# Self-attention and the last stage of a decoder as one stage, with the tail's pieces inside the attention's steps

## The chip, the core and the metric

The kernel runs on one core of a Trainium2 chip. A core has a matrix engine (TensorE, PE in the rows; its weight loads are shown apart as PEld), three engines for everything else (VectorE or DVE, ScalarE or ACT, GpSimd or POOL), SyncE (SP), which here issues the transfers, and 16 DMA engines. Every engine runs its own queue of instructions in order and waits on semaphores that the other engines raise. TensorE writes into PSUM banks (128 rows of 512 fp32 words), which VectorE and ScalarE read.

The metric is the device time of one execution in microseconds (us). The kernel before took 1593.73 us, the median of three runs (1583.15, 1593.73 and 1594.35).

## The reference, cut to what matters

The kernel computes a decoder of two layers over x, 16 sequences of 256 tokens of width 128. The first three sublayers (a selective scan, a cross-attention, a routed feed-forward) stay as they are. The change concerns the last three:

```python
x = layernorm(x + self_attn(x))           # 16 heads of 8, rope, causal softmax, output projection
x = layernorm(x + cross_attn(x, ctx))     # layernorm, one head of 128 over 64 context tokens, output projection
x = layernorm(x + ffn(x))

def act_quant(x):                         # in bitlinear(x, w): act_quant(x) @ ternary(w).T
    scale = 127.0 / clip(max(abs(x), axis=-1), 1e-05)
    return clip(round(x * scale), -128.0, 127.0) / scale

def ffn(x):                               # 128 -> 512 -> 128
    gate = silu(bitlinear(x, w_gate))
    up = bitlinear(x, w_up)
    return bitlinear(gate * up, w_down)
```

## The kernel before, in words

The program is a chain of stages, each a block with one queue per engine: `mb` (scan), `xa` (first cross-attention), `ff` (routed feed-forward), `sa` (self-attention, `attn_stage`, line 1665 on) and `tl` (the tail, `tail_stage`, line 2180 on: second cross-attention, quantised feed-forward, three layernorms). `sa` writes its output to DRAM and `tl` loads it from there. What depends on the context and weights alone (`Ahead`: folded keys `kk`, their constants `c0`, folded values `vo`, the ternary weights `wt`) is worked out inside the `ff` stage and kept in SBUF.

**Self-attention.** A unit is one sequence of 256 tokens (two tiles of 128), so there are 16 units. All engines walk through the same list `STEPS` of pairs (i, c), i from -2 to 19 and c from 0 to 7; a step belongs to one pair of heads. I number the steps 8 (i + 2) + c: step 16 is the first with maxima, 143 the last, and 163 the last of all with work, the norm of unit 15. In step (i, c) TensorE computes the scores of unit i for a first time, for their row maxima (`maxima`, into the banks `mps`, three of them, `MR = 3`), VectorE takes the maxima of the pair's two heads (`top_of`, the reduction in line 2001, one for each bank), and, one unit behind, TensorE computes the scores a second time, transposed and with the maximum taken off (`scores`, two banks `sps`), ScalarE takes the exponential (`weights`, line 1928), and in every other step TensorE multiplies by the values (`values`, bank `ops`). Each unit's other work is spread over the steps and uses two further banks, `ba` and `bb`, in a fixed rotation: at c = 0 the input is turned, at 1 the negated maxima, at 2 the queries, keys and values are projected and VectorE adds their bias (line 2029), at 3 and 4 the keys are turned and copied by VectorE (line 2034), at 4 and 5 the outputs are turned and divided, at 5 and 6 the queries are turned, at 6 and 7 the attention's output is turned and projected. At c = 0 and 1 VectorE also adds the residual and takes its statistics, at 2 GpSimd takes the inverse root (line 2165 ends it), at 3 ScalarE writes the norm (`normalise`, line 1959). The seven banks `mps`, `sps`, `ba` and `bb` plus `ops` fill the eight banks of PSUM. GpSimd prepares queries and keys (rope, split in bf16 parts).

**The tail.** A unit is two sequences, 512 tokens in four tiles, so there are 8 units. A loop over v works on four units at once, one in each part of its work, and most buffers are double. PSUM banks are set aside by purpose: two for the gates `gps`, two for `ups`, `tps` for bf16 transposes, `dps`, `sps`, `ops`. For one unit: turn the tokens (L2301), copy them (L2392), scores against the 64 context tokens (L2308), statistics, softmax (L2501 to L2511, exponential L2396, product L2650), turn the weights (L2316, L2401), values (L2320), residual, norm, row maxima, round (GpSimd L2644 adds 1.5 * 2^23, VectorE L2551 subtracts it and writes bf16), turn in bf16 (L2328). Then, for each tile: gate and up (L2336, L2337), Silu on ScalarE (L2420), the gated product on VectorE (L2558), its row maximum (L2561), growth and rounding (ScalarE L2426, GpSimd L2657, which writes bf16), turn in bf16 (L2347), copy (L2432), down (L2356), residual (L2575), statistics, root, norm (L2439).

## Time and profile before

| | us |
|---|---|
| median of three runs | 1593.73 |
| the profiled execution | 1581.66 |
| its span, first to last instruction | 1579.7 |
| self-attention, within the span | about 998 to 1361 |
| tail, within the span | about 1362 to 1579.7 |

Busy shares over the span: TensorE 77%, VectorE 68%, ScalarE 57%, GpSimd 59%. These are averages over stages with different limits, so they say little by themselves: the stretch 998 to 1361 has TensorE busy 318.85 us of 363.00, and 1362 to 1579.7 has it busy 109.40 us of 217.70. A granted clock (PEclk) of 1.00 is TensorE's upper level, 2.4 GHz, and 0.50 its lower one, 1.2 GHz. A row of the timeline gives the start, the duration, the engine, the line, the operation and the tiles (out<-in); "x4" is the number of instructions that it puts together, and square brackets give the idle time of that engine ahead of them with what ended it.

### The profile page before, as it was taken

To read this page: it belongs to the slowest core of one execution; us is meant where nothing else is said; L and a number is where in the kernel's file an instruction comes from. 1 tells how busy PE (TensorE), PEld (TensorE's weight loads), DVE (VectorE), ACT (ScalarE), POOL (GpSimd) and SP (SyncE) were. 2 spreads that over 40 slices of the span, in tenths; PEclk is the share of its full clock that TensorE was granted. 3 is DMA by queue.
4 is the path that set the end of the run, shared out by engine and by line. 5 is a ranking of instruction groups with operands and counts; after the bars stand their busy time and mean duration, and the time that the engine had idled before them with its cause. 6 is when DMAs were issued, how large, how long until landed. Compare 5 with 4: busy or idle time off the path is not lost. (4 is left out here: it accounts for less than half of the span.)

```text
span 1579.7 us, 22671 instructions
## 1 busy us (share of the span) xinstructions
PE 1216.5 (77%) x7378; PEld 695.5 (44%) x7378; DVE 1068.9 (68%) x2024; ACT 906.2 (57%) x1510; POOL 939.2 (59%) x1011
## 2 busy tenths in 40 slices
PE   4789889889887589999834776289999998456652
PEld 2234434434442335666632776145555554334421
DVE  1699999999989445667642565266767665258862
ACT  3686686687684146555502665046666667256663
POOL 1688998998988303444427245476666661146664
PEclk9699999999999899999967999589999999655555
DMA  4121231231220200000072300100000000100000
GB/s 140 63 94 41 94 108 45 90 103 48 86 94 20 84 16 7 11 10 11 1 219 71 82 26 24 40 11 12 15 16 15 12 9 10 40 14 21 14 14 20
DMA packets 60450, 73.11 MB, mean 46 GB/s; under 512 B 7216, under 2 KB 48880, under 8 KB 59952
## 3 DMA queue, kind: packets, MB, share of 16 engines
q1 hardware_dynamic: 56880, 65.03, 13.0%
q0 software_dynamic: 2304, 4.79, 0.8%
q10 hardware_dynamic: 1152, 1.85, 0.3%
q8 instruction: 61, 1.00, 0.3%
q14 instruction: 53, 0.43, 0.1%
HBM read 57.62 MB, written 14.04 MB: 45 GB/s over the span
## 5 line engine op out<-in xcount | busy, mean ns | idle before, releaser
L656 POOL TENSOR_TENSOR mb_g<-mb_h,mb_crep 128x1024 f32<-128x1024 f32 x128 | 300.4, 2361 | 57.5 <-DVE mb_h L587 48.7
L587 DVE TENSOR_TENSOR_SCAN mb_h<-mb_dA,mb_dBx 128x1024 f32<-128x1024 f32 x128 | 291.5, 2277 | 9.2 <-issue 8.6
L350 PE MATMUL mb_yps<-mb_g,mb_ident 128*128 128x512 f32 x512 | 250.0, 612 | 28.2 <-POOL mb_g L656 28.2
L580 DVE TENSOR_TENSOR mb_dBx<-mb_du,mb_dBx 128x1024 f32<-128x1024 f32 x128 | 155.0, 1211 | 40.9 <-POOL mb_du L688 31.5
L460 ACT ACTIVATE mb_dA<-mb_dl,mb_a_neg 128x510 f32<-128x510 f32 x256 | 166.4, 710 | 24.1 <-DVE mb_h L587 23.9
L2001 DVE TENSOR_REDUCE sa_mx<-sa_mps 128x3 f32<-128x384 f32 x256 | 130.5, 552 | 55.0 <-PE sa_mps L1811 52.6
L1928 ACT ACTIVATE sa_p<-sa_sps 128x384 f32<-128x384 f32 x256 | 112.2, 493 | 94.8 <-PE sa_sps L1827 93.1
L350 PEld LDWEIGHTS mb_yps<-mb_g,mb_ident 128*128 128x128 f32 x512 | 97.4, 194 | 122.7 <-issue 69.7
L1060 POOL TENSOR_TENSOR xa_e<-xa_e,xa_rc 128x1024 f32<-128x1024 f32 x32 | 60.9, 1902 | 135.0 <-DVE xa_rc L1021 135.0
L337 PE MATMUL mb_dBx<-mb_bc,mb_sel 128*128 128x512 bf16 x256 | 79.2, 393 | 11.2 <-DVE mb_h L587 11.0
L1018 DVE TENSOR_REDUCE xa_sm<-xa_e 128x16 f32<-128x1024 f32 x32 | 39.0, 1220 | 63.3 <-ACT xa_e L962 63.3
L2657 POOL TENSOR_SCALAR tl_hq<-tl_hr 128x512 bf16<-128x512 f32 x32 | 61.5, 1921 | 18.2 <-ACT tl_hr L2426 16.2
L855 PE MATMUL xa_sps<-xa_kall,xa_xT 128*128 128x512 f32 x128 | 64.8, 631 | 7.1 <-ACT xa_xT L939 7.1
L370 PE MATMUL mb_wk<-mb_xnT,mb_w_tap 128*128 128x512 f32 x128 | 63.8, 625 | 1.8 <-ACT mb_xz L472 0.9
L890 PE MATMUL xa_ops<-xa_vp,xa_pT 128*128 128x128 f32 x512 | 62.4, 276 | 1.7 <-ACT xa_pT L957 1.1
L337 PEld LDWEIGHTS mb_dBx<-mb_bc,mb_sel 128*128 128x128 bf16 x256 | 23.9, 100 | 84.0 <-issue 52.8
L890 PEld LDWEIGHTS xa_ops<-xa_vp,xa_pT 128*128 128x128 f32 x512 | 59.6, 192 | 2.1 <-ACT xa_pT L957 1.3
L2347 PE MATMUL tl_tps<-tl_identb,tl_hq 128*128 128x128 bf16 x128 | 16.6, 311 | 56.4 <-POOL tl_hq L2657 56.4
L957 ACT ACTIVATE xa_pT<-xa_tp 128x1024 f32<-128x1024 f32 x32 | 32.7, 1023 | 42.7 <-PE xa_tp L869 42.7
L1425 PE MATMUL ff_hps<-ff_xsT,ff_w1t 128*128 128x128 f32 x320 | 44.6, 286 | 14.6 <-DVE ff_hb L1578 14.6
L472 ACT ACTIVATE mb_xz<-mb_wk,mb_conv_b 128x512 f32<-128x512 f32 x16 | 11.0, 687 | 74.0 <-PE mb_wk L370 74.0
L1811 PE MATMUL sa_mps<-sa_mask_q,sa_identb 128*128 128x256 bf16 x256 | 51.6, 284 | 0.0
(407 smaller groups left out, 2994.2 us busy)
## 6 DMA issues: line engine op xcount, KB each, us to landing
mb_crep<-mb_c_rows SPq DMA_DIRECT2D x64, 512.0 KB, 3.9
ff_w<-ff_w_w SPq DMA_DIRECT2D x2, 2048.0 KB, 10.6
x_sorted<-ff_xs SPq DMA_DIRECT2D x1, 2640.0 KB, 12.6
ff_xs<-x_sorted SPq DMA_DIRECT2D x10, 264.0 KB, 5.1
mb_xt<-x SPq DMA_DIRECT2D x8, 256.0 KB, 4.1
x<-mb_xo SPq DMA_DIRECT2D x8, 256.0 KB, 2.3
xa_xt<-x SPq DMA_DIRECT2D x16, 128.0 KB, 2.1
sa_xt<-x SPq DMA_DIRECT2D x16, 128.0 KB, 2.1
```

The lines of the kernel that those rows point to most:

```text
L337: m = pe.matmul(dBx[S % RP][:, e, :], sel[:, 2 * i + e, :], bc[u % 2][:], start=True, stop=True)
L350: m = pe.matmul(yps[:], ident[:], g[S % R][:, e, :], start=False, stop=(i == Q - 1 and e == 1))
L370: m = pe.matmul(wk[:], w_tap[:, c, j * P:(j + 1) * P], xnT[:, :, c:c + T], start=(c == 0), stop=(c == DC - 1))
L460: a = A(dA[S % R][:, e, :, 1:], dl[j][:, :, 1:], ACT.Exp, scale=a_neg[:, j, 2 * i + e:2 * i + e + 1])
L580: V.tensor_tensor(dBx[S % RP][:], du[j][:].unsqueeze(1).broadcast_to([P, 2, N]), dBx[S % RP][:], ALU.mult).then_inc(dBx_done, 1)
L587: V.tensor_tensor_scan(h[S % R][:].rearrange("p e n -> p (e n)"), dA[S % R][:].rearrange("p e b t -> p (e b t)"), dBx[S % RP][:].rearrange ...
L656: G.tensor_tensor(g[S % R][:], h[S % R][:], crep[:, 2 * i:2 * i + 2, :], ALU.mult).then_inc(g_done, 1)
L855: m = pe.matmul(sps[q][:, c, :], xT[u % 2][:, q * P:(q + 1) * P], kall[:, u, 8 * c:8 * c + 8, :], start=True, stop=True)
L890: m = pe.matmul(ops[:, q * D:(q + 1) * D], pT[i % PR][:, a, :], vp[u % VR][:, a, :], start=(a == 0), stop=(a == PAIRS - 1))
L1928: A(p[q % 2][:, h % 4, :], sps[h % 2][:, 0:3 * P], ACT.Exp).then_inc(exp_done, 1)
L2001: V.tensor_reduce(mx[:, h, :], mps[(NH * u + h) % MR][:, 0:3 * P].rearrange("p (b k) -> p b k", k=P), axis=AX.X, op=ALU.max).then_inc(max_ ...
L2657: G.tensor_scalar(hq[k][:, t, :], hr[k][:, t, :], ROUND, 127.0, ALU.subtract, ALU.min).then_inc(hq_done, 1)
```

## The change

`attn_stage` and `tail_stage` become one `joint_stage`. The attention's steps stay, with two banks for the maxima (`MR = 2`) in place of three, and the bank that this gives back, `tb`, is the one bank through which all of the tail's matmuls and turns go. The tail's work for unit u is cut into pieces. The piece with the number `at` runs in step 52 + 16 u + at (`due`), so a new tail unit starts every 16 steps, which is every two attention units, and one tail unit is spread over 28 steps. `STEPS` grows to hold the tail of the last units (i up to 23). A TensorE piece (`tail_bank`) first waits until the bank's reader of the piece before it is done. In the last tail unit alone, when the maxima are over, the gates rotate through three banks: `tb` and the two of `mps`.

Inside the tail's work: the attention's norm writes into SBUF (`x4`, two buffers), so that the trip through DRAM goes; each tile's gate and up have 256 columns each in the one bank and come in two halves, so that a unit has eight gates; Silu becomes a Tanh (both halves of a sum are put together as (tanh + 1) * gate, times up), which takes two products on VectorE for each half; the rounding that wrote bf16 on VectorE (L2551) and GpSimd (L2657) goes, the rounded values are turned in fp32 and the added constant is subtracted when ScalarE copies them out of PSUM; most tail buffers are single. The scratch of `Ahead` moves into the `ff` stage's memory. One more tile (`bo_l`) is loaded ahead of the stage, and VectorE sets four more small things. The order of instructions has 13 loads of a ScalarE function table in the old tail (7 at line 2420, 6 at 2396), and in the new stage one. The last unit's output is stored by SP at its step 27.

```diff
-def attn_stage(nc, x_in, x_out, w):
+def joint_stage(nc, x_in, x_out, w, wl, ready):
...
-    MR, XR, XBR, VR, KR = 3, 3, 6, 5, 3
+    MR, XR, XBR, VR, KR = 2, 3, 6, 5, 3
+    UB, F, ROUND, S = 2, ready.F, ready.ROUND, ready.S
+    wt, wmean, kk, c0, vo = ready.wt, ready.wmean, ready.kk, ready.c0, ready.vo
+    TT, TU, FH = UB * NT, U // UB, F // 2
+    N, FC, SOFT = TT * P, F // P, D ** -0.5
+    BASE, PERIOD = 8 * 6 + 4, 16
...
+        x4 = [s.sb(f"x4{k}", [P, TT, D]) for k in range(2)]
...
+        tb = s.ps("tb", [P, 512])
...
-        STEPS = [(i, c) for i in range(-2, U + 4) for c in range(PAIRS)]
+        STEPS = [(i, c) for i in range(-2, U + 8) for c in range(PAIRS)]
+        GATES = (11, 12, 13, 14, 15, 18, 19, 20)
+        MID = {0: ("tokens", 0), 1: ("scores", 0), 5: ("weights", 0), 23: ("hidden", 0), 24: ("hidden", 2),
+               25: ("down", 0), **{at: ("gate", n) for n, at in enumerate(GATES)}}
+        END = {5: ("values", 0), 10: ("rounded", 0), 23: ("hidden", 1), 24: ("hidden", 3)}
+        per_unit = {"gate": len(GATES), "hidden": TT}
+        emptied_by = {"tokens": yT_ev, "scores": scaled, "weights": eT_ev, "values": r5_done, "rounded": xqT_ev,
+                      "gate": h_done, "hidden": hT_ev, "down": r7_done}
...
+        def due(i, c, at):
+
+            u, rest = divmod(PAIRS * (i + 2) + c - BASE - at, PERIOD)
+            return [u] if rest == 0 and 0 <= u < TU else []
+
+        turns = [(u, name, n) for i, c in STEPS for where in (MID, END) for at, (name, n) in where.items()
+                 for u in due(i, c, at)]
+
+        last_banks = [tb] + mps
+
+        def bank_at(u, name, n):
+
+            return n % len(last_banks) if u == TU - 1 and name == "gate" else 0
+
+        def tail_bank(pe, u, name, n):
+
+            k = bank_at(u, name, n)
+            before = [turn for turn in turns[:turns.index((u, name, n))] if bank_at(*turn) == k]
+            if before:
+                v, last, m = before[-1]
+                pe.wait_ge(emptied_by[last], v * per_unit.get(last, 1) + m + 1)
+            elif k > 0:
+                pe.wait_ge(max_done, NH * U)
...
-                ahead(pe, max_done, NH * u + 2 * a - 1)
+                ahead(pe, max_done, NH * u + 2 * a + 2 - MR)
...
+            def gate_up(u, n):
+                tail_bank(pe, u, "gate", n)
+                t, half = divmod(n, 2)
+                pe.wait_ge(xqT_ev, u + 1)
+                bank = last_banks[bank_at(u, "gate", n)]
+                for k in range(2):
+                    m = pe.matmul(bank[:, k * FH:(k + 1) * FH], xqT[:, t * P:(t + 1) * P],
+                                  wt[:, k, half * FH:(half + 1) * FH], start=True, stop=True)
+                m.then_inc(gu_mm, 1)
+
+            def turn_hidden(u, t):
+                tail_bank(pe, u, "hidden", t)
+                pe.wait_ge(hr_done, TT * u + t + 1)
+                for k in range(FC):
+                    m = pe.transpose(tb[:, k * P:(k + 1) * P], hh[:, t, k * P:(k + 1) * P], ident[:])
+                m.then_inc(hT_mm, 1)
+
+            def down(u):
+                tail_bank(pe, u, "down", 0)
+                pe.wait_ge(hT_ev, TT * u + TT)
+                for t in range(TT):
+                    for k in range(FC):
+                        m = pe.matmul(tb[:, t * D:(t + 1) * D], hqT[:, t, k * P:(k + 1) * P],
+                                      wt[:, 2, k * P:(k + 1) * P], start=(k == 0), stop=(k == FC - 1))
+                m.then_inc(down_mm, 1)
...
                     scores(us, a)
+                for u in due(i, c, 0):
+                    turn_tokens(u)
+                for u in due(i, c, 1):
+                    context_scores(u)
+                for u in due(i, c, 5):
+                    turn_weights(u)
+                for u in due(i, c, 23):
+                    turn_hidden(u, 0)
+                for u in due(i, c, 24):
+                    turn_hidden(u, 2)
+                for u in due(i, c, 25):
+                    down(u)
+                for n, at in enumerate(GATES):
+                    for u in due(i, c, at):
+                        gate_up(u, n)
                 if c % 2 == 0:
                     uv, q = (i - 1, c // 2 - 2) if c >= 4 else (i - 2, c // 2 + 2)
                     if on(uv):
...
+                for u in due(i, c, 5):
+                    context_values(u)
+                for u in due(i, c, 10):
+                    turn_rounded(u)
+                for u in due(i, c, 23):
+                    turn_hidden(u, 1)
+                for u in due(i, c, 24):
+                    turn_hidden(u, 3)
...
+            def take_rounded(u):
+                sc.wait_ge(xqT_mm, u + 1)
+                ahead(sc, gu_mm, per_unit["gate"] * u)
+                A(xqT[:], tb[:], ACT.Identity, bias=neg_round[:, 0:1]).then_inc(xqT_ev, 1)
+
+            def gate(u, n):
+                m = u * per_unit["gate"] + n
+                sc.wait_ge(gu_mm, m + 1)
+                ahead(sc, h_done, m - 1)
+                A(gt[m % 2][:], last_banks[bank_at(u, "gate", n)][:, 0:FH], ACT.Tanh, scale=gu[:, n // 2, 0:1]).then_inc(g_done, 1)
+
+            def grow(u, t):
+                sc.wait_ge(hsc_done, u + 1)
+                A(hh[:, t, :], hh[:, t, :], ACT.Identity, bias=rounder[:, 0:1],
+                  scale=hsc[:, t:t + 1]).then_inc(hr_done, 1)
+
+            def take_hidden(u, t):
+                sc.wait_ge(hT_mm, TT * u + t + 1)
+                ahead(sc, down_mm, u)
+                A(hqT[:, t, :], tb[:], ACT.Identity, bias=neg_round[:, 0:1]).then_inc(hT_ev, 1)
...
+                for u in due(i, c, 2):
+                    soft_exp(u)
+                for u in due(i, c, 11):
+                    take_rounded(u)
+                for u in due(i, c, 24):
+                    take_hidden(u, 1)
+                for u in due(i, c, 25):
+                    take_hidden(u, 3)
                 us, a = scored(i, c)
                 if on(us):
                     weights(us, 2 * a), weights(us, 2 * a + 1)
+                for n, at in enumerate(GATES):
+                    for u in due(i, c, at):
+                        gate(u, n)
...
+            def gated(u, n):
+                t, half = divmod(n, 2)
+                m = u * per_unit["gate"] + n
+                dve.wait_ge(g_done, m + 1)
+                ahead(dve, h_done, m - 1)
+                bank = last_banks[bank_at(u, "gate", n)]
+                then(V.scalar_tensor_tensor(gg[m % 2][:], gt[m % 2][:], 1.0, bank[:, 0:FH], ALU.add, ALU.mult))
+                if half == 0:
+                    ahead(dve, hT_mm, TT * (u - 1) + t + 1)
+                V.scalar_tensor_tensor(hh[:, t, half * FH:(half + 1) * FH], bank[:, FH:F], gs[:, t:t + 1], gg[m % 2][:], ALU.mult,
+                                       ALU.mult).then_inc(h_done, 1)
+                if half == 0:
+                    return
+                dve.wait_ge(h_done, m + 1)
+                i = V.tensor_reduce(ham[:, t:t + 1], hh[:, t, :], axis=AX.X, op=ALU.max, apply_absolute_value=True)
+                if t < TT - 1:
+                    return
+                then(i)
+                then(V.tensor_scalar(ham[:], ham[:], 1e-5, 1.0 / 127.0, ALU.max, ALU.mult))
+                V.reciprocal(hsc[:], ham[:]).then_inc(hsc_done, 1)
+                then(V.tensor_scalar(hs[:], ham[:], wmean[:, 2:3], None, ALU.mult))
...
+                for u in due(i, c, 0):
+                    of_tokens(u)
+                for u in due(i, c, 1):
+                    soften(u)
+                for u in due(i, c, 2):
+                    total(u)
+                for u in due(i, c, 6):
+                    residual5(u)
+                for u in due(i, c, 7):
+                    shifted5(u)
+                for u in due(i, c, 8):
+                    scale_x(u)
+                for n, at in enumerate(GATES):
+                    for u in due(i, c, at):
+                        gated(u, n)
+                for u in due(i, c, 25):
+                    residual7(u)
+                for u in due(i, c, 26):
+                    shifted7(u)
 
...
+            def grow_x(u):
+                pool.wait_ge(scx_done, u + 1)
+                ahead(pool, xqT_mm, u)
+                for t in range(TT):
+                    i = G.tensor_scalar(xr[:, t, :], x5[u % 2][:, t, :], scx[:, t:t + 1], ROUND, ALU.mult, ALU.add)
+                i.then_inc(xr_done, 1)
+
             for i, c in STEPS:
+                for u in due(i, c, 1):
+                    power_in(u)
+                for u in due(i, c, 3):
+                    weigh(u)
+                for u in due(i, c, 7):
+                    power5(u)
+                for u in due(i, c, 9):
+                    grow_x(u)
+                for u in due(i, c, 26):
+                    power7(u)
...
-def tail_stage(nc, x_in, x_out, w, ahead):
...
-            def quant_h(u, t):
-                k = u % 2
-                pool.wait_ge(hr_done, NT * u + t + 1)
-                past(pool, hT_mm, 2 * (u - 2) + t // 2 + 1)
-                G.tensor_scalar(hq[k][:, t, :], hr[k][:, t, :], ROUND, 127.0, ALU.subtract,
-                                ALU.min).then_inc(hq_done, 1)
```

How this stands in the queues, at two places. First VectorE in the middle of an attention unit, from the projection (c = 2) to the second turned keys (c = 4). `sa_mx` are the maxima of two heads, `sa_qkv` the biased projection, `sa_kT` the turned keys; before:

```order
L2001 TENSOR_REDUCE sa_mx<-sa_mps 128x3 x2
L2029 TENSOR_TENSOR sa_qkv<-sa_bb,sa_bqkv 128x384
L2029 TENSOR_TENSOR sa_qkv<-sa_ba,sa_bqkv 128x384
L2001 TENSOR_REDUCE sa_mx<-sa_mps 128x3 x2
L2034 COPY sa_kT<-sa_ba 128x1024
L2001 TENSOR_REDUCE sa_mx<-sa_mps 128x3 x2
L2034 COPY sa_kT<-sa_bb 128x1024
```

and now, where `sa_gt` is the tanh, `sa_gg` its product with the gate, `sa_hh` the gated value and `sa_ham` its row maximum:

```order
L2267 TENSOR_REDUCE sa_mx<-sa_mps 128x3 x2
L2295 TENSOR_TENSOR sa_qkv<-sa_bb,sa_bqkv 128x384
L2295 TENSOR_TENSOR sa_qkv<-sa_ba,sa_bqkv 128x384
L2402 SCALAR_TENSOR_TENSOR sa_gg<-sa_gt,sa_tb 128x256
L2405 SCALAR_TENSOR_TENSOR sa_hh<-sa_tb,sa_gs,sa_gg 128x256
L2410 TENSOR_REDUCE sa_ham<-sa_hh 128x1
L2267 TENSOR_REDUCE sa_mx<-sa_mps 128x3 x2
L2300 COPY sa_kT<-sa_ba 128x1024
L2402 SCALAR_TENSOR_TENSOR sa_gg<-sa_gt,sa_tb 128x256
L2405 SCALAR_TENSOR_TENSOR sa_hh<-sa_tb,sa_gs,sa_gg 128x256
L2267 TENSOR_REDUCE sa_mx<-sa_mps 128x3 x2
L2300 COPY sa_kT<-sa_bb 128x1024
```

The two products of a half gate, and after every second half the row maximum, stand behind the attention's work of each of these steps and ahead of the next step's maxima.

Second TensorE in the last step of an attention unit (c = 7), where the attention's output is projected into `bb`. `sa_mps` are the scores for the maxima, `sa_sps` the transposed ones; before:

```order
L1805 MATMUL sa_mps<-sa_kT,sa_qT 128x256 x2
L1808 MATMUL sa_mps<-sa_kT,sa_qT 128x128 x2
L1811 MATMUL sa_mps<-sa_mask_q,sa_identb 128x256 x2
L1821 MATMUL sa_sps<-sa_qmT,sa_kT 128x256 x2
L1824 MATMUL sa_sps<-sa_qmT,sa_kT 128x128 x2
L1827 MATMUL sa_sps<-sa_mask_k,sa_identb 128x256 x2
L1890 MATMUL sa_bb<-sa_woT,sa_aT 128x128 x2
L1805 MATMUL sa_mps<-sa_kT,sa_qT 128x256 x2
```

and now:

```order
L1899 MATMUL sa_mps<-sa_kT,sa_qT 128x256 x2
L1902 MATMUL sa_mps<-sa_kT,sa_qT 128x128 x2
L1905 MATMUL sa_mps<-sa_mask_q,sa_identb 128x256 x2
L1915 MATMUL sa_sps<-sa_qmT,sa_kT 128x256 x2
L1918 MATMUL sa_sps<-sa_qmT,sa_kT 128x128 x2
L1921 MATMUL sa_sps<-sa_mask_k,sa_identb 128x256 x2
L2031 MATMUL sa_tb<-ah_wt,sa_xqT 128x256 x2
L1984 MATMUL sa_bb<-sa_woT,sa_aT 128x128 x2
L1899 MATMUL sa_mps<-sa_kT,sa_qT 128x256 x2
```

The gate's two matmuls into `tb` stand between the step's scores and its other attention work, so the projection and the next step's maxima stand behind their wait for the bank.

## Rows read from the trace of the kernel before

**Rows 1.** Stretches: us, busy PE, PEld, DVE, ACT, POOL, clock, DMA, GB/s.

```profile
1121.00:1141.00 20.00, 19.61 (x234) 10.76 (x233) 14.05 (x37) 13.44 (x28) 13.12 (x26) 1.00 0.05 15
...
1340.00:1360.00 20.00, 11.44 (x129) 6.34 (x128) 4.42 (x18) 10.02 (x24) 2.72 (x8) 0.93 0.05 14
1361.00:1368.00 7.00, 0.34 (x2) 0.35 (x3) 0.99 (x7) 0.00 (x0) 0.00 (x0) 0.50 0.39 107
...
1460.00:1481.00 21.00, 13.62 (x68) 9.55 (x68) 17.03 (x58) 14.43 (x24) 13.70 (x14) 0.52 0.05 13
1545.00:1579.00 34.00, 7.55 (x58) 5.95 (x58) 9.18 (x37) 10.28 (x17) 11.38 (x7) 0.50 0.05 15
```

**Rows 2.** Timeline: first matmuls of four steps (52, 64, 72, 144), and the attention's last norm.

```profile
1111.44 0.28 PE L1805 MATMUL sa_mps<-sa_kT,sa_qT 64*128 64x256 bf16 x2
...
1140.81 0.28 PE L1805 MATMUL sa_mps<-sa_kT,sa_qT 64*128 64x256 bf16 x2
...
1160.49 0.28 PE L1805 MATMUL sa_mps<-sa_kT,sa_qT 64*128 64x256 bf16 x2
...
1333.50 0.28 PE L1821 MATMUL sa_sps<-sa_qmT,sa_kT 64*128 64x256 bf16 x2 [0.52 <-ACT sa_p L1928]
...
1359.39 0.88 ACT L1959 ACTIVATE sa_xo<-sa_r,sa_shift,sa_rstd 128x128 f32<-128x128 f32 x2 [3.75 <-POOL sa_shift L2165]
```

**Rows 3.** Timeline of VectorE in one attention unit, 1140 to 1161.

```profile
1148.63 0.56 DVE L2029 TENSOR_TENSOR sa_qkv<-sa_bb,sa_bqkv 128x384 f32<-128x384 f32 x1 [1.66 <-PE sa_bb L1859]
...
1153.44 0.69 DVE L2034 COPY sa_kT<-sa_bb 128x1024 bf16<-128x1024 bf16 x1 [0.91 <-PE sa_bb L1792]
...
1159.32 1.02 DVE L2001 TENSOR_REDUCE sa_mx<-sa_mps 128x3 f32<-128x384 f32 x2 [1.73 <-PE sa_mps L1811]
```

**Rows 4.** Groups by line and shape, the tail: busy us, mean ns, idle before.

```profile
L2657 POOL TENSOR_SCALAR tl_hq<-tl_hr 128x512 bf16<-128x512 f32 x32 | 61.5, 1921 | 18.2 <-ACT tl_hr L2426 16.2
L2558 DVE SCALAR_TENSOR_TENSOR tl_hh<-tl_ups,tl_gu,tl_gt 128x512 f32<-128x512 f32 x32 | 23.9, 748 | 24.7 <-ACT tl_gt L2420 24.7
...
L2561 DVE TENSOR_REDUCE tl_ham<-tl_hh 128x1 f32<-128x512 f32 x32 | 21.9, 686 | 1.1
L2420 ACT ACTIVATE tl_gt<-tl_gps,tl_gu 128x512 f32<-128x512 f32 x32 | 20.8, 679 | 0.6 <-PE tl_ups L2337 0.5
...
L2575 DVE SCALAR_TENSOR_TENSOR tl_r<-tl_dps,tl_hs,tl_x 128x128 f32<-128x128 f32 x32 | 9.0, 345 | 18.3 <-PE tl_dps L2356 18.3
...
L2551 DVE TENSOR_SCALAR tl_xq<-tl_xr 128x512 bf16<-128x512 f32 x8 | 3.4, 424 | 0.9 <-POOL tl_xr L2644 0.9
```

**Rows 5.** Timeline of a lone tail unit: start of the first, end of the last.

```profile
1367.66 1.12 PE L2301 MATMUL tl_sps<-tl_ident,tl_x 128*128 128x128 f32 x4 [11.25 <-DMA tl_identb<-tl_w_identb]
1368.87 0.60 ACT L2392 ACTIVATE tl_xT<-tl_sps 128x512 f32<-128x512 f32 x1 [8.60 <-PE tl_sps L2301]
1369.52 1.97 PE L2308 MATMUL tl_sps<-ah_kk,tl_xT 128*128 128x64 f32 x8 [0.75 <-ACT tl_xT L2392]
1371.52 0.86 DVE L2501 SCALAR_TENSOR_TENSOR tl_e<-tl_sps,tl_irstd,ah_c 128x64 f32<-128x64 f32 x4 [2.97 <-PE tl_sps L2308]
...
1375.15 1.06 PE L2316 MATMUL tl_ops<-tl_ident,tl_e 128*64 128x128 f32 x4 [3.67 <-POOL tl_e L2650]
1376.90 2.07 PE L2320 MATMUL tl_ops<-ah_vo,tl_pT 64*128 64x128 f32 x8 [0.68 <-ACT tl_pT L2401]
...
1554.93 2.92 ACT L2426 ACTIVATE tl_hr<-tl_hh,tl_rounder,tl_hsc 128x512 f32<-128x512 f32 x4 [5.56 <-DVE tl_hs L2567]
...
1567.02 1.13 DVE L2575 SCALAR_TENSOR_TENSOR tl_r<-tl_dps,tl_hs,tl_x 128x128 f32<-128x128 f32 x4 [12.06 <-PE tl_dps L2356]
1568.18 0.87 DVE L2580 BATCH_NORM_STATS2 tl_stats<-tl_r 128x6 f32<-128x128 f32 x4
...
1569.76 1.03 POOL L2630 TENSOR_TENSOR tl_rstd<-tl_mv,tl_half_neg 128x4 f32<-128x4 f32 x1 [6.01 <-DVE tl_mv L2585]
1571.02 1.65 ACT L2439 ACTIVATE tl_xo<-tl_r,tl_shift,tl_rstd 128x128 f32<-128x128 f32 x4 [5.12 <-DVE tl_shift L2590]
```

More of the change, by code:

```diff
@@ L1267, in switch_stage @@
     with Stage(nc, "ff") as s:
+        ahead.scratch(s, w_ahead)
         ident = s.sb("ident", [P, P])
@@ new lines, in turn_weights, with context_values @@
+            def turn_weights(u):
+                tail_bank(pe, u, "weights", 0)
+                pe.wait_ge(norm_done, u + 1)
+                for t in range(TT):
+                    m = pe.transpose(tb[0:S, t * P:(t + 1) * P], e[:, t, :], ident[:])
+                m.then_inc(eT_mm, 1)
+            def context_values(u):
+                tail_bank(pe, u, "values", 0)
+                pe.wait_ge(eT_ev, u + 1)
+                for t in range(TT):
+                    m = pe.matmul(tb[:, t * D:(t + 1) * D], eT[:, t * P:(t + 1) * P], vo[:, UB * u + t // NT, :],
+                                  start=True, stop=True)
+                m.then_inc(o_mm, 1)
@@ L1956, in normalise @@
                 sc.wait_ge(shift_done, u + 1)
+                unit, at = u // UB, NT * (u % UB)
+                if at == 0:
+                    ahead(sc, yT_mm, unit - 1)
+                    ahead(sc, ivar, unit - 1)
+                    ahead(sc, yb_done, unit - 1)
+                for t in range(NT):
+                    a = A(x4[unit % 2][:, at + t, :], r[:, t, :], ACT.Identity, bias=shift[:, t:t + 1],
+                          scale=rstd[:, t:t + 1])
+                a.then_inc(xo_done, 1)
@@ L2061, in stats_of, with then, of_tokens @@
                 i.then_inc(var_done, 1)
+            count = itertools.count(1)
+            def then(i):
+                i.then_inc(tail_own, 1)
+                dve.wait_ge(tail_own, next(count))
+            def of_tokens(u):
+                dve.wait_ge(xo_done, UB * u + UB)
+                ahead(dve, irstd_done, u)
+                for t in range(TT):
+                    i = V.bn_stats(istats[:, t, :], x4[u % 2][:, t, :])
+                then(i)
+                for t in range(TT):
+                    i = V.bn_aggr(imv[:, t, :], istats[:, t, :])
+                then(i)
+                V.tensor_scalar_add(imv[:, :, 1], imv[:, :, 1], EPS).then_inc(ivar, 1)
@@ new lines, in soften @@
+            def soften(u):
+                dve.wait_ge(t_mm, u + 1)
+                dve.wait_ge(irstd_done, u + 1)
+                ahead(dve, eT_mm, u)
+                for t in range(TT):
+                    keys = (UB * u + t // NT) * S
+                    i = V.scalar_tensor_tensor(e[:, t, :], tb[:, t * S:(t + 1) * S], irstd[:, t:t + 1],
+                                               c0[:, keys:keys + S], ALU.mult, ALU.add)
+                i.then_inc(scaled, 1)
+                dve.wait_ge(scaled, u + 1)
+                then(V.tensor_reduce(emx[:], e[:], axis=AX.X, op=ALU.max))
+                V.tensor_tensor(e[:], e[:], emx[:].unsqueeze(2).broadcast_to([P, TT, S]),
+                                ALU.subtract).then_inc(sub_done, 1)
@@ L2687, in bf16_bits @@
+                for u in due(i, c, 0):
+                    bias_tokens(u)
 def bf16_bits(a):
```

726 lines of the change are left out of this document (229 added, 497 removed).

## The prediction

> **What bounds the kernel now.** I read the stretches first [rows 1], then two step clocks in the timeline [rows 2], then the waits of VectorE inside one attention unit [rows 3], and last the prices of the old tail's operations [rows 4, 5]. In the attention stage TensorE is busy 19.61 of 20 us at a granted clock of 1.00 (2.4 GHz) while VectorE has 14.05, ScalarE 13.44 and GpSimd 13.12 [rows 1]: TensorE is the bound, and one unit of eight steps lasts 1160.49 - 1140.81 = 19.68 us [rows 2]. In the tail stage nobody is full: of 21 us, about one tail unit, TensorE is busy 13.62 at a granted clock of 0.52 (mostly its lower level, 1.2 GHz), VectorE 17.03, ScalarE 14.43 and GpSimd 13.70 [rows 1]. That stage is bound by the order in which its engines wait for each other. Its two ends are worse: 7 us with almost nothing between the stages, and 34 us at the end with VectorE at 9.18 [rows 1]. From the last step with maxima onwards the old kernel needs 1579.7 - 1333.50 = 246.2 us [rows 2].
>
> **The frame of the sum.** The stages ahead of the attention keep their order of instructions, and I give them nothing. The new stage loads one more tile and sets four more small things on VectorE ahead of its semaphore: 0.4 us. Two banks for the maxima in place of three make TensorE wait for the second reduction of a pair as well as the first; writing the eight steps out with [rows 2, 3], that costs about 0.5 us at two places of a unit, at most one reduction of 0.5 us per step, so 2 us (0 to 18) for the 4.5 units before any tail work. So step 52, where tail unit 0 begins, moves from 1111.44 [rows 2] to 1113.8. What then has to be found is the length of 92 joint steps (52 to 143; 222.1 us before), of the 20 steps that drain the attention, and of the last tail unit, alone.
>
> **A joint period** is 16 steps: two attention units and one tail unit. VectorE's share of attention is 14.05 / 20 x 19.68 = 13.8 us per unit, 27.7 us per period. Its share of the tail was 17.03 us. The change takes out the bf16 rounding (0.42) and the four products of 512 columns (4 x 0.75), and puts in sixteen products of 256 columns and one of eight columns (0.2) [rows 4]. The trace has no product of 256 columns; it has 0.748 us for 512 and 0.345 for 128 [rows 4], so the bounds are 0.35 and 0.75, and the straight line between them gives 0.48. That is 17.0 - 0.4 - 3.0 + 7.7 + 0.2 = 21.5 us, and VectorE needs 49.2 us per period (47.1 or 53.5 at the bounds). TensorE needs 2 x 19.2 = 38.4 for attention (19.68 less a wait of 0.4) and for the tail something between 13.62 and half of it, 6.8, since the old tail ran at 1.2 GHz for most of its time [rows 1]; I take 9, above the half, because the hidden tokens are now turned in fp32. That is 47.4. ScalarE has 26.4 + about the 14.4 of the old tail = 41. GpSimd has 25.8 + 13.7 less its rounding of the hidden values, 1.92 us x 4 [rows 4], about 32. So the bound passes from TensorE to VectorE, with TensorE close behind it.
>
> Two engines that are both full cannot stay full in this order. VectorE's queue holds, per step, the two reductions (1.0 us), then attention's work, then the tail piece; TensorE's holds maxima, scores, the tail piece, then values and turns. I laid the sixteen steps out from the prices above, 0.05 to 0.1 us for each pass. VectorE then stands idle for: the projection in two steps, 1.8 and 1.2 us (1.66 per unit already now, [rows 3]); the turned keys and outputs in two steps, 1.0 and 1.4 (0.91 now, [rows 3]); the tanh of three gates, 0.25, 0.65 and 1.0, where ScalarE had first the softmax's exponential or three attention copies to do; maxima after light steps, 0.75; the fifth norm and two inverse roots on GpSimd, 0.5. That is 8.6 us. Long waits at the end of a unit like the 1.73 in [rows 3] disappear. So a period is 49.2 + 8.6 = 57.8, say **58 us** against 39.4 before. 92 steps are 5.75 periods, 333.5, less 8.4 us that the first period lacks because no earlier tail unit fills it: 325 us, to 1438.8.
>
> VectorE: DVE Perf Modes of the Trainium skill (section on the TRN2 errata) says that each VectorE instruction carries a fixed extra cost and advises tiles of 512 elements or more, which speaks against cutting the gates in halves. Its table, 120 + N cycles at 0.96 GHz out of PSUM, would make a half 0.39 us (an estimate), sixteen of them 6.3 in place of 7.7, and the span 8 us shorter than mine; its direction agrees with the 0.748 and 0.345 of the trace, its size is below them.
>
> **The drain** (steps 144 to 163). Attention alone drained from 1333.50 to 1360.3 [rows 2]. Now one tail unit's pieces run in the same steps, one after another through the single bank `tb`, and TensorE falls back to 1.2 GHz once the scores are over, as it does now at the end of attention (0.93 in 1340 to 1360, 0.50 after [rows 1]). With the lone unit's rows [rows 5] a round of the bank costs: turning tokens, copy, context scores, scaled 4.8; three gates of the unit ahead 3 x 2.3 (0.5 matmuls, 0.45 tanh, 0.96 two products, passes); weights, copy, values, residual 4.8; four turned hidden tiles at about 2.1 each, down and its residual 12; rounded tokens and copy 2.1; gates 0 to 4, 11.5. That is 42 us for 16 steps, and the four steps before it cost about 13: 55 us, to 1493.8.
>
> **The last unit** repeats that round to the first gate, 30.6 us. Its eight gates go through three banks, so they are bound by VectorE: 8 x 0.96 + 4 x 0.69 + 2.1 for the first and for the scales, 12.5 (one bank would make it about 20). Growing the hidden values 2.92, their turns 7, down 2.3, residual, statistics, root, norm 6 [rows 5]: 61.3 us in all. From the end of the last norm to the end of the span it is 1579.7 - 1572.7 = 7.0 now [rows 5], and stays. Sum: 1493.8 + 61.3 + 7.0 = 1562 us.
>
> Against the profiled span of 1579.7 this is 17.6 us less, 1.1%. The profiled execution took 1581.7 us, 0.8% less than the median 1593.7 of the runs shown; taking the same 17.6 off the median, I predict **1576 us**.
>
> **Rivals.** (1) The engines slip past each other better than my table lets them: TensorE works up to a step ahead, and a period comes down towards VectorE's 49.2. For it speaks that attention itself runs at 98% now [rows 1]; against it, that every tail piece waits for an empty `tb`, so that TensorE can't run ahead where there is one. At 52 us a period it is 6 x 5.75 = 34.5 us better: 1542. (2) Slower: `tb` makes the engines take turns. A tail piece blocks TensorE's queue until the last reader of the piece before is done; behind it stand values, turns and the next maxima, for which VectorE waits, and each period has eighteen such handovers (five turns and products, eight gates, four hidden tiles, down). In my table about half of them cost nothing. If each costs a third of a us more, a period is 64, the joint steps cost 34.5 more: 1611. From 61 us a period on nothing is gained; above 63.8 it is slower by over 1%. That the old tail, with a bank per purpose, leaves VectorE idle 4 of 21 us [rows 1] speaks for it. (3) TensorE is granted 1.2 GHz in parts of the joint steps, since it now waits in most of them; in the drain, where it waits after every pair of scores, the row shows 0.93 [rows 1]. At 0.93 its 47.4 become 51, still under 58; if a third of the 3.6 shows, that is 7 us: 1583. (4) The drain and the lone unit hide nothing and cost a tenth more, 12 us: 1588.
>
> **Chances.** My forecast, a period of 55 to 61 with all else as worked out, gets 0.50 (1559 to 1594, its own range); rival 1 gets 0.20, rival 2 0.20, rivals 3 and 4 0.10. A measurement of this kernel can tell about 1% from no change, that is 16 us. The forecast's faster half and rival 1 give faster 0.47; its slower half, rivals 3 and 4 give same 0.34; rival 2 gives slower 0.19. The range runs from rival 1's 1540 to rival 2's 1612, which also holds a product at its bounds (47.1 or 53.5, -12 or +25 us).
>
> **What would show it.** Right: 19.68 becomes 29 us between two attention units, VectorE 17 of 20 busy and TensorE 16 to 17 in the joint steps with the clock at 1.00, `sa_hh` and `sa_gg` at 0.48, step 52 to step 144 in 325, the last attention norm 55 later, the last store 61 after that, no table load between exponentials and tanh. Wrong: a unit of 26 (rival 1) or 32 us (rival 2, with TensorE's idle time ahead of `sa_tb` or of what stands behind it); a clock under 0.95 in the joint steps; a drain or a last unit off by more than 10 us.

## The result, and the profile after

| | before | changed | best of the experiments (`best_b`) |
|---|---|---|---|
| median, us | 1592.63 (4 runs; 1583.15 to 1594.35) | 1565.74 (4 runs; 1563.92 to 1567.75) | 1527.27 (6 runs; 1522.91 to 1534.81) |
| ratio to the kernel before, 95% interval | | 0.9861 (0.9819 to 0.9902) | 0.9628 (0.9605 to 0.9652) |
| span of the profiled execution | 1579.7 | 1564.5 | 1532.9 |
| of it, from the attention's first instruction on | 580.8 | 557.3 | 525.1 |

The change makes the kernel 1.4% faster; forecast was 1576 us, 1.1%. `best_b` was timed beside runs of the kernel before with a median of 1585.73.

First the stretches of the changed kernel, the view of [rows 1]: attention alone, one joint period of 16 steps, the drain, the last tail unit (us, busy PE, PEld, DVE, ACT, POOL, clock, DMA, GB/s).

```profile
1095.00:1115.00 20.00, 19.28 (x228) 10.57 (x228) 13.74 (x35) 13.12 (x26) 13.12 (x26) 1.00 0.03 9
1178.18:1234.45 56.27, 48.35 (x532) 27.95 (x533) 46.84 (x141) 38.96 (x80) 32.68 (x62) 1.00 0.04 11
1442.52:1495.75 53.23, 33.55 (x284) 19.34 (x284) 31.89 (x111) 32.12 (x70) 10.53 (x21) 0.78 0.04 11
1495.75:1555.05 59.30, 26.21 (x114) 16.22 (x114) 27.13 (x96) 22.89 (x44) 7.37 (x10) 0.50 0.02 5
```

A period takes 56.27 us, in which TensorE is busy 48.35 and VectorE 46.84, at a granted clock of 1.00 (2.4 GHz). Neither is full: 8 and 9.5 us are idle.

Next the timeline with the clocks that cut these stretches, the view of [rows 2] and [rows 5]: the attention's first instruction, the first matmuls of the steps 52, 68, 84 and 144, the last norm of the attention, and that of the tail.

```profile
1007.25 0.06 DVE L2246 MEMSET sa_half_neg<- 128x1 f32 x1 [11.09 <-PEq L29]
...
1124.34 0.29 PE L1899 MATMUL sa_mps<-sa_kT,sa_qT 64*128 64x256 bf16 x2 [0.17 <-DVE sa_mx L2267]
...
1178.18 0.29 PE L1899 MATMUL sa_mps<-sa_kT,sa_qT 64*128 64x256 bf16 x2 [0.90 <-DVE sa_mx L2267]
...
1234.45 0.29 PE L1899 MATMUL sa_mps<-sa_kT,sa_qT 64*128 64x256 bf16 x2 [0.90 <-DVE sa_mx L2267]
...
1442.52 0.28 PE L1915 MATMUL sa_sps<-sa_qmT,sa_kT 64*128 64x256 bf16 x2 [0.30 <-ACT sa_p L2108]
...
1494.89 0.86 ACT L2143 ACTIVATE sa_x<-sa_r,sa_shift,sa_rstd 128x128 f32<-128x128 f32 x2
...
1553.40 1.65 ACT L2194 ACTIVATE sa_xo<-sa_r,sa_shift,sa_rstd 128x128 f32<-128x128 f32 x4 [6.15 <-DVE sa_shift L2436]
```

The waits of two periods (1178.18 to 1291.39; engine and line, what it waited for, us in total, times, the longest):

```profile
DVE sa_qkv L2295 <- PE sa_bb L1953: 6.4, 4, 1.9
DVE sa_kT L2300 <- PE sa_bb L1886: 5.0, 4, 1.4
DVE sa_gg L2402 <- ACT sa_gt L2178: 2.1, 4, 0.8
DVE sa_mx L2267 <- PE sa_mps L1905: 0.9, 3, 0.3
DVE sa_shift L2436 <- POOL sa_rstd L2564: 0.5, 2, 0.3
...
PE sa_mps L1899 <- DVE sa_mx L2267: 10.8, 16, 1.2
PE sa_tb L2031 <- DVE sa_hh L2405: 2.3, 7, 0.4
```

Each of the two engines waits for the other: VectorE for the projection and the turned keys (up to 1.9 and 1.4 us at a time, where [rows 3] has 1.66 and 0.91), TensorE for the maxima. For the bank `tb` TensorE waits 1.15 us of a period ahead of the gates. The prices of the new products, which [rows 4] lacked (busy us, mean ns, idle before):

```profile
L2178 ACT ACTIVATE sa_gt<-sa_tb,sa_gu 128x256 f32<-128x256 f32 x16 | 7.8, 490 | 0.0
L2405 DVE SCALAR_TENSOR_TENSOR sa_hh<-sa_tb,sa_gs,sa_gg 128x256 f32<-128x256 f32 x16 | 7.7, 484 | 0.6
L2402 DVE SCALAR_TENSOR_TENSOR sa_gg<-sa_gt,sa_tb 128x256 f32<-128x256 f32 x16 | 6.6, 411 | 2.4 <-ACT sa_gt L2178 2.1
```

### The profile page after: what moved, and what is told of

Read it like the earlier page. It is cut to its first block and busy times, and to the rows that moved or that the text cites. A ratio compares the mean times of both kernels' runs of the same rounds, so it can differ in the third digit from the quotient of the medians.

```text
span 1564.5 us, 23021 instructions
## 1 busy us (share of the span) xinstructions
PE 1209.3 (77%) x7420; PEld 693.4 (44%) x7442; DVE 1093.1 (70%) x2122; ACT 895.2 (57%) x1545; POOL 877.6 (56%) x979
## 5 line engine op out<-in xcount | busy, mean ns | idle before, releaser
L337 PE MATMUL mb_dBx<-mb_bc,mb_sel 128*128 128x512 bf16 x234 | 73.9, 391 | 15.9 <-DVE mb_h L587 14.8
L1899 PE MATMUL sa_mps<-sa_kT,sa_qT 64*128 64x256 bf16 x256 | 38.6, 284 | 42.5 <-DVE sa_mx L2267 41.6
L337 PEld LDWEIGHTS mb_dBx<-mb_bc,mb_sel 128*128 128x128 bf16 x256 | 23.8, 99 | 87.1 <-issue 51.7
L2564 POOL TENSOR_TENSOR sa_rstd<-sa_mv,sa_half_neg 128x4 f32<-128x4 f32 x16 | 16.3, 1019 | 75.2 <-DVE sa_mv L2432 47.5
L1640 POOL DMA_INDIRECT x_sorted<-ah_tokens,ff_slot x32 | 31.5, 984 | 38.4 <-DVE ff_ended L1557 29.1
```

The lines of the kernel that those rows point to most:

```text
L337: m = pe.matmul(dBx[S % RP][:, e, :], sel[:, 2 * i + e, :], bc[u % 2][:], start=True, stop=True)
```

## The experiments

Lengths of a period below go from the first maxima of step 68 to those of step 84, as in the rows above.

**The stages ahead.** The changed kernel starts the attention 8.3 us later than the kernel before, though its stages ahead are the same but for the place of one set of buffers.

> The kernel before, unchanged, profiled once more. In the two profiles at hand the attention's first instruction comes at 998.9 us before and 1007.2 after, and most of these 8.3 us stand in the routing of the stage ahead, where TensorE's granted clock was at its upper level before and at its lower level after (four turns of 0.63 us against 1.09). Theory: the clock there falls by chance from one execution to the next, so this profile may start the attention anywhere from 998 to 1008, and the clock in 803 to 818 goes with it. Rival: moving the scratch of the context's keys into that stage costs it 6 to 8 us, and this profile starts the attention at 998 to 1000 with the upper level again.

This profile started the attention at 1000.5, the next one of the same stages (`before_two_banks`) at 1005.8. The stretch from 803 to 818, in the routing, with TensorE's clock third from the end of the row. The kernel before:

```profile
803.00:818.00 15.00, 11.66 (x88) 11.57 (x87) 5.63 (x12) 2.21 (x4) 0.00 (x0) 0.73 1.07 265
```

The changed kernel:

```profile
803.00:818.00 15.00, 15.00 (x76) 15.00 (x74) 2.58 (x4) 2.39 (x4) 0.68 (x2) 0.50 1.03 244
```

`last_one_bank`, an experiment that has the changed kernel's stages ahead:

```profile
803.00:818.00 15.00, 11.21 (x85) 11.22 (x85) 2.77 (x4) 2.39 (x4) 4.76 (x2) 0.73 0.75 173
```

From the stage's first instruction to the first use of the routing's scores it takes 20.0 us where the clock rises early and 26.4 where it stays at its lower level, with the same instructions. Of the eleven profiles with the changed stages four show 20.0 to 20.2, one 23.4, six 26.0 to 26.4; the three with the old ones show 20.0 each. So the changed code can have the fast routing. The routing makes 6.4 of the 8.3 us; the other 1.9 are less than the spread that the profiles show far ahead of it, where the second stage began anywhere from 542 to 549 us. Whether the slow routing comes more often with the buffers moved, three profiles can't tell; this stays open. Everything below is therefore measured from the attention's first instruction on.

**Two banks for the maxima.**

```diff
-    MR, XR, XBR, VR, KR = 3, 3, 6, 5, 3
+    MR, XR, XBR, VR, KR = 2, 3, 6, 5, 3
-                ahead(pe, max_done, NH * u + 2 * a - 1)
+                ahead(pe, max_done, NH * u + 2 * a + 2 - MR)
```

> The kernel before with two banks for the maxima in place of three, nothing else. The prediction gave 0.5 us at two places of an attention unit at most, 2 us for 4.5 units. The changed kernel needs 88.3 us for its first 36 steps where the kernel before needs 83.9. Theory: that is the two banks, 0.5 us for each unit, so the unit of 19.68 us becomes 20.1 to 20.3 and the 16 units cost 7 to 9 us. Rival: it is the new stage's start and the queue's other changes, and the unit stays under 19.8, the cost under 2 us.

One unit (steps 64 and 72, as the second and third of [rows 2]) is now 20.14 us:

```profile
1152.30 0.28 PE L1805 MATMUL sa_mps<-sa_kT,sa_qT 64*128 64x256 bf16 x2
...
1172.44 0.28 PE L1805 MATMUL sa_mps<-sa_kT,sa_qT 64*128 64x256 bf16 x2
```

The first 36 steps take 88.1 us (83.9 with three banks, 88.3 in the changed kernel), and the whole from the first maxima to the last 313.8 in place of 303.8, 10 us (7 to 9 expected). A steady unit loses 0.46, in two steps of 0.23; the first unit alone, where TensorE has no second scores behind the maxima, loses 2.9, and the two units behind it 0.2 each. So nearly all of the changed kernel's loss ahead of the tail work, 4.2 of 4.4 us, is the two banks.

**The last unit's three banks.**

```diff
-            return n % len(last_banks) if u == TU - 1 and name == "gate" else 0
+            return 0
```

> The changed kernel with the last unit's gates in the one bank tb like all others. In the changed kernel the eight gates take 1525.7 to 1536.9, 11.2 us. By the prediction one bank makes each gate 0.61 + 0.47 + 0.42 + 0.48 and three passes, 2.15 us, and so 17 to 18 in all: the span 6 to 7 us longer. Rival: the three banks do nothing, since VectorE needs 0.9 us for each half and 0.7 for each row maximum anyway: under 2 us.

The eight gates, from the first matmul to the reciprocal behind the last row maximum, last 18.1 us here:

```profile
1522.88 0.58 PE L2031 MATMUL sa_tb<-ah_wt,sa_xqT 128*128 128x256 bf16 x2 [0.87 <-ACT sa_xqT L2172]
1525.01 0.61 PE L2031 MATMUL sa_tb<-ah_wt,sa_xqT 128*128 128x256 bf16 x2 [1.54 <-DVE sa_hh L2405]
...
1540.96 0.18 DVE L2415 RECIPROCAL sa_hsc<-sa_ham 128x4 f32<-128x4 f32 x1
```

and 12.2 in the changed kernel:

```profile
1525.69 0.59 PE L2031 MATMUL sa_tb<-ah_wt,sa_xqT 128*128 128x256 bf16 x2 [0.87 <-ACT sa_xqT L2172]
...
1537.86 0.18 DVE L2415 RECIPROCAL sa_hsc<-sa_ham 128x4 f32<-128x4 f32 x1
```

One bank makes every gate 2.15 us. The three banks are worth 5.9 us, once, a little under the 6 to 7 expected.

**What sets a period: more work for TensorE.** In `gate_up` the loop `for k in range(2)` became `for k in (0, 1) * 4`.

> The changed kernel with the two matmuls of each gate issued four times into the same place, which adds 48 matmuls of 256 columns to a period of 16 steps. Theory (VectorE sets the period of 56.3 us, 46.8 busy and 9.5 of waits and passes; TensorE has 48.3): TensorE gets 5 to 6 us more work per period, 54, and the period grows by less than half of that, to 57 to 59. Rival (the handovers of the one bank set it): each of the eight holds of the bank gets longer by 0.65 us, and the period by 5 or more, to 61 or above.

```profile
1179.99:1237.08 57.09, 52.83 (x581) 32.70 (x582) 46.88 (x141) 39.65 (x81) 32.69 (x62) 1.00 0.04 11
```

TensorE has 4.5 us more, the period 0.8 more. That a gate's hold of the bank gets longer by 0.65 us costs next to nothing, so the handovers of `tb` don't set the joint period. Behind step 144 it is otherwise: from there to the end of the tail's last norm this run takes 123.4 us (1448.09 to 1571.53) where the changed kernel takes 112.5. These 10.9 us are over twice what the joint steps lost (4.9), and together they make the stage 15.8 us longer. There the tail's pieces run one after another, at a clock of 0.78 and 0.50 in the changed kernel; how much of the 10.9 us is the longer hold and how much the slower matmuls, the run doesn't show.

The counterpart is `for k in (0, 1, 2, 3) * 2` in `turn_hidden`. It was added when the other runs had led to a theory "by step" (worked out under the next heading): an engine's work counts only in the steps where the other engine waits for it.

> The changed kernel with the four turns of each hidden tile issued twice into the same place, in pieces 7 and 8 of a period. It is the counterpart of the gates' matmuls issued four times, which put 4.5 us more on TensorE in pieces 11 to 20 and cost 0.7 us of a period. Here 16 turns more are 2.0 to 2.4 us more on TensorE. Theory by step: in pieces 5 to 10 TensorE sets the time, so nearly all of it shows, and the period goes from 56.3 to 58.0 to 58.7. Rival (VectorE sets the time in all pieces, and TensorE's 8 idle us take it in): below 57.2.

```profile
1175.39:1232.53 57.14, 49.91 (x549) 29.71 (x550) 46.61 (x141) 39.35 (x80) 32.74 (x62) 1.00 0.04 11
```

TensorE has only 1.6 us more, and the period 0.9: over half of it shows, against less than a fifth for the gates. In the two steps themselves 1.2 us show; the steps behind give 0.4 back. The period, 57.14, lies just inside the rival's range (below 57.2) and outside that of the theory by step (58.0 to 58.7). So the theory's forecast missed, and only the direction, a larger share than the gates', speaks for it. The turns also hold `tb` longer, and the run can't tell that from TensorE's queue.

**Less work for VectorE.**

```diff
-                then(V.scalar_tensor_tensor(gg[m % 2][:], gt[m % 2][:], 1.0, bank[:, 0:FH], ALU.add, ALU.mult))
...
-                V.scalar_tensor_tensor(hh[:, t, half * FH:(half + 1) * FH], bank[:, FH:F], gs[:, t:t + 1], gg[m % 2][:], ALU.mult,
+                V.scalar_tensor_tensor(hh[:, t, half * FH:(half + 1) * FH], bank[:, FH:F], gs[:, t:t + 1], gt[m % 2][:], ALU.mult,
```

> The changed kernel without the product (tanh + 1) * gate: the second product takes the tanh itself, so the gate's factor is missing from the result. VectorE loses eight products of 0.41 us and their passes, 3.6 us of a period of 16 steps. Theory (VectorE sets the period): 56.3 becomes 52.5 to 53.5. Rival (TensorE is as good as full with its 48.3 and its waits): the period stays above 55.

```profile
1175.33:1230.12 54.79, 47.38 (x533) 28.26 (x534) 44.00 (x133) 38.81 (x82) 32.76 (x62) 1.00 0.04 11
```

VectorE is busy 2.8 us less than in the changed kernel's period, and 1.5 show: 54.79 lies between the two theories (52.5 to 53.5, above 55), and both miss. The copies of the keys on ScalarE (`take_keys` moved, the same two waits):

> The changed kernel with the turned keys copied by ScalarE in place of VectorE. VectorE loses four copies of 0.68 us and two waits of 1.16 and 1.35 us in a period; ScalarE, busy 39 of 56.3, gains four copies of 1.02. Theory (VectorE sets the period): 51.5 to 53.5, with TensorE's 48.3 next. Rival (ScalarE runs in order, so its exponentials come later and TensorE waits for the banks of the scores): above 55.

```profile
1178.01:1234.42 56.41, 48.33 (x533) 27.95 (x534) 44.78 (x137) 42.51 (x85) 32.69 (x62) 1.00 0.04 11
```

VectorE is busy 2.1 us less, and nothing is gained. The waits show why, and it is not the rival's reason (VectorE's first two, of two periods):

```profile
DVE sa_rc L2307 <- PE sa_ba L1965: 7.5, 4, 2.0
DVE sa_qkv L2302 <- PE sa_bb L1953: 6.1, 4, 1.9
```

VectorE no longer waits for the turned keys (5.0 before) and waits 7.5 us for the turned outputs, which TensorE issues right behind them, without a wait for ScalarE in between. In such a step TensorE's queue sets when VectorE is through, and work taken off VectorE only makes its wait longer. From this I formed the theory by step that the runs below, and `hidden_twice` above, test: a period is one chain that passes between the two engines, and an engine's work counts only in the steps where the other one waits for it.

> The changed kernel with five of the six small instructions that split the negated maxima moved from VectorE to GpSimd (the maxima get a second buffer for it). That takes 1.3 us off VectorE in the first step of each attention unit (c = 0), 2.6 us in a period. The copies of the keys took 2.7 us off VectorE elsewhere and gained nothing, since VectorE then waited for the turned outputs of the same step. Theory by step: in pieces 5 to 10 of a period TensorE sets the time and VectorE has room, in pieces 0 to 4 and 11 to 15 VectorE never waits; the first steps of attention units are pieces 4 and 12, so all of it counts: 56.3 becomes 53.7 to 54.5. Rival (TensorE sets all of it, and VectorE's work is worth next to nothing anywhere): above 55.8.

```profile
1175.36:1229.58 54.22, 48.25 (x533) 28.03 (x533) 44.99 (x131) 39.48 (x82) 36.37 (x73) 1.00 0.04 11
```

As expected: 54.2, 2.1 us shorter, for 1.9 us less work on VectorE, where the keys' copies took 2.1 us off it and gained nothing. (The expectation says that VectorE never waits in pieces 0 to 4 and 11 to 15; that was too strong, it waits at 0 and at 14, as the next one says.) The time from one maxima to the next, averaged over two periods, shows where it went: piece 4 from 3.80 to 2.57 us and piece 12 from 4.28 to 3.17, both first steps of an attention unit.

**Filling VectorE's waits.** In VectorE's queue `residual5` and the fourth `gated` go ahead of `bias`, and `of_tokens` ahead of `take_keys`.

> The changed kernel with three tail pieces of VectorE put ahead of the attention's work in their step: the residual (piece 6) and the fourth half gate (piece 14) ahead of the projection's bias, and the tokens' statistics (piece 0) ahead of the turned keys. In the changed kernel VectorE waits 1.88 and 1.19 us for the projection and 1.16 us for the turned keys in these steps, while the tail piece behind is ready. Theory (these waits are VectorE's, and lie on the path): 3 to 4 us of each period go, 56.3 becomes 52.3 to 53.5, and the span gets 17 to 23 us shorter. Rival (TensorE then waits for the banks of projection and keys, which are emptied later): under 1 us per period.

```profile
1177.16:1231.22 54.06, 47.59 (x533) 27.99 (x533) 46.71 (x141) 38.99 (x81) 32.75 (x62) 1.00 0.04 11
```

The period is 54.06, 2.2 us shorter where 3 to 4 were expected; 4.2 us of waits were filled, and half came back in new places (the maxima, the turned keys in `ba`, the tanh). The span got 12.1 us shorter, and 14.1 from the attention's first instruction on (543.2), which is less than expected too; 4.0 of the 14.1 lie behind step 144.

**Silu in place of Tanh.** `ACT.Silu`, one product, and the scales to match.

> The changed kernel with Silu in place of Tanh and then one product for each half gate in place of two, the same values otherwise. The old tail has 13 table loads of 1.28 us, with Silu and the exponential in turns. Theory: every gate brings two loads, 16 in a period, 20 us, so ScalarE has 59 us of work and the period goes from 56.3 to 60 or more although VectorE has 3.6 us less. Rival (the loads lie in ScalarE's idle 17 us): the period falls to 53 as it would without the first product.

One period, and ScalarE's table loads over two (1182.85 to 1321.03):

```profile
1182.85:1250.27 67.42, 53.96 (x533) 30.31 (x534) 43.82 (x133) 59.67 (x96) 33.94 (x65) 0.87 0.03 9
...
L2178 ACT ACT_TABLE_LOAD x17 | 21.8, 1283 | 0.3
L2108 ACT ACT_TABLE_LOAD x16 | 20.5, 1283 | 0.3
```

The period is 67.4 us, the time of the one run 1648.67. Sixteen or seventeen table loads in a period put 21 us on ScalarE, which is now the fullest engine (59.67 of 67.42, against 38.96 of 56.27 with Tanh); TensorE waits more, and its granted clock, 0.87, is lower too. How much of the 11 us is the clock, this run doesn't show. Tanh is what lets the gates lie between the exponentials without a load; it is worth far more than the eight products it adds, which cost 1.5 us of a period.

**Together.** `best_a` joins `vector_order` and `negate_pool` and lets `hidden` rotate through the three banks in the last unit:

```diff
-            return n % len(last_banks) if u == TU - 1 and name == "gate" else 0
+            return n % len(last_banks) if u == TU - 1 and name in ("gate", "hidden") else 0
```

> Three edits on the changed kernel: the order of VectorE (54.2 us per period by itself), the split of the negated maxima on GpSimd, and the last unit's four turned hidden tiles through three banks in place of one, as its gates are. Theory by step: the two edits on the period act in different steps and add up, 51.7 to 52.6 us; the last unit's turns and copies, 1538.1 to 1547.3 in the changed kernel, get 2 to 4 us shorter since the turns lie beside the growth. The span gets 25 to 30 us shorter than the changed kernel's from the attention's first instruction on (557.3 there). Rival: TensorE is the bound once VectorE has 4 us less, and the period stays above 53.5.

```profile
1178.92:1231.84 52.92, 47.69 (x533) 28.04 (x534) 44.44 (x131) 38.91 (x80) 35.96 (x71) 1.00 0.04 12
```

The period is 52.92 us, a little above the expectation (51.7 to 52.6), and the stage 532.5, 24.8 less, just short of the 25 to 30 expected. From the start of the growth to the end of the last norm the last unit takes 13.2 us in place of 17.0. GpSimd is late in one place (VectorE's waits of two periods):

```profile
DVE sa_e L2335 <- POOL sa_irstd L2569: 2.1, 2, 1.0
```

`best_b` takes that away by the order of GpSimd's queue alone:

```diff
-                if c == 0 and on(i + 1):
-                    parts_k(i + 1)
+                if c == 5 and on(i + 2):
+                    parts_k(i + 2)
...
-                for u in due(i, c, 0):
+                for u in due(i, c, 2):
                     bias_tokens(u)
```

> The three edits of the run before, and on GpSimd the split of the keys moved from the first step of a unit to step 5 of the unit ahead, and the tail's biased tokens from piece 0 to piece 2. In the run before GpSimd was late at one place: VectorE waited 1.0 us for the inverse root of the tokens (piece 1) and TensorE 0.9 us behind it for the bank, and piece 2 took 4.09 us where it takes 2.98 with the order alone. Theory: that place falls away, the period goes from 52.9 to 51.6 to 52.0, and the stage needs 524 to 528 us from the attention's first instruction to the end (532.5 in the run before, 557.3 in the changed kernel, 580.8 before). The median is then 0.965 to 0.975 of the kernel before. Rival: the bank's next handover is late anyway, and the period stays at 52.7 or above, the stage at 531 or above.

```profile
1171.72:1223.72 52.00, 47.34 (x532) 28.07 (x533) 43.95 (x131) 38.68 (x80) 36.56 (x72) 1.00 0.04 12
```

VectorE's wait for the inverse root of the tokens is gone. The period is 52.0, the stage 525.1, both as expected, and the kernel 3.7% faster than the kernel before, a little more than the 2.5 to 3.5% expected.

## Why the prediction was right, and where it wasn't

| step of the sum, us | before | predicted | measured |
|---|---|---|---|
| attention's first instruction to step 52 | 112.5 | 114.9 | 117.1 |
| steps 52 to 144 | 222.1 | 325 | 318.2 |
| one period of 16 steps | | 58 | 56.3 |
| step 144 to the end of the attention's last norm | 26.8 | 55 | 53.2 |
| last tail unit alone | | 61.3 | 59.3 |
| end of the last norm to the end of the span | 7.0 | 7.0 | 9.5 |
| from the attention's first instruction on | 580.8 | 563.1 | 557.3 |

Each measured number is a difference of two clocks in the timeline above, or of [rows 2] and [rows 5]. The stage gained 23.5 us where 17.6 were forecast. The profile of the changed kernel lost 8.3 of them in the stages ahead, by the routing's clock for the most part, so that its span, 1564.5, lies close to the 1562 of the sum partly by luck. The medians differ by 26.9, the two profiled executions by 15.2: the kernel before was profiled in one of 1581.66 us, 11 below its median, the changed kernel within a microsecond of its own. In which stage the other runs of the kernel before took the 11 us, no profile shows. That the median came out 10 us below the forecast of 1576 is therefore not the stage's doing alone: it was 5.8 us shorter than forecast.

**The frame.** Mis-sized: two banks cost 4.2 us in place of 2 for the 4.5 units. The price of a steady unit was about right (0.46, and 2 / 4.5 = 0.44); what the sum lacked is the first unit, 2.9. The bounds, 0 to 18, held. The rest of the frame, new loads and small settings, is 0.2 us (28.8 us to the first maxima, 28.6 before).

**The period.** The sum of the places came out near: VectorE busy 46.84 (49.2 forecast), TensorE 48.35 (47.4), ScalarE 38.96 (41), GpSimd 32.68 (32). The waits of a period were 3.2 us for the projection (1.8 + 1.2 forecast), 2.5 for turned keys (1.0 + 1.4), 1.05 for the tanh (1.9), 0.45 for maxima (0.75), 0.25 for a root (0.5). So VectorE was busy 2.4 us less than forecast and idle 9.4 us in place of 8.6, and the period ended 1.7 below the 58. The products of 256 columns cost 0.41 and 0.48 us (0.48 forecast). By the Trainium skill's table (VectorE: DVE Perf Modes, the section on the TRN2 errata), 120 + N cycles at 0.96 GHz out of PSUM, they would cost 0.39 us, an estimate; both measured prices lie above it.

What failed is the sentence that the bound passes to VectorE with TensorE close behind. The experiments show no engine whose work is the length of a period: 2.8 us off VectorE's busy time gave 1.5, 2.1 off it gave nothing, 1.9 off it elsewhere gave 2.1; 4.5 more on TensorE cost 0.8, 1.6 more elsewhere 0.9. The forecast held since it added waits place by place, not since it named the right engine. The theory by step explains the signs; its sizes are coarse, as `one_product`, `vector_order` and `hidden_twice` show, so it is supported and not proven.

**The drain and the last unit** were worked out from a lone unit's rows [rows 5] at the lower clock, which the stretches show (0.78 and 0.50), and are off by 2 us each. The gates in three banks were put at 12.5 us and took 12.2, in one bank at about 20 and took 18.1. The end is 2.5 us longer than assumed. It is 9.4 to 9.5 us in all eleven profiles of the joint stage, so it belongs to the stage and not to one execution; its cause stays open.

**The rivals.** (1) Engines slipping past each other: not in the changed kernel, but 52.0 us is what `best_b` reaches once order and one engine's small work are changed. (2) Handovers of `tb`: in the joint steps the bank is waited for, 1.15 us of a period ahead of the gates, but longer holds cost little; behind step 144 the same longer gates cost 10.9 us. (3) The clock: 1.00 in the period shown, 0.97 in the next. (4) A dearer drain and last unit: both were cheaper.

## What to carry to other kernels

When two stages share their engines step by step, cost each wait in its place: a sum of busy time names the full engines, but a microsecond taken off one of them is worth a microsecond only in the steps where somebody waits for it. Before moving work, look at what its engine waits for right behind it; if the other engine's next result is late anyway, the wait only moves, and a change of order (a ready piece ahead of a waiting one) or work taken off in the other steps gives more. Try such edits in the drain as well: work that costs little beside another stage (4.9 us here) can cost more where little runs beside it (10.9). Measure a stage from its own first instruction: here a clock that rose or didn't rise in a stage ahead was worth 6.4 us, over a quarter of the 23.5 that the stage gained.

## What the runs showed of the hardware that I had not expected

The same routing code took 20.0 or 26.4 us, by whether TensorE's granted clock rose within the first microseconds of its turns (0.73 in the mean of that stretch) or stayed at its lower level, 1.2 GHz (0.50). In the joint steps, by contrast, TensorE was idle 8 of 56 us in short pieces, and the granted clock was 1.00 in the period shown and 0.97 in the next.
